# Scaling P's rows by their inverse sums on GpSimd instead of VectorE

**Profiler page.** How to read it: one execution, slowest core, us unless ns; L and a number is a source line. 1 busy time by engine, 2 the same in 40 slices (tenths; PEclk the granted TensorE clock), 3 DMA queues, 4 the chain that set the end, 5 groups by cost and what they waited for, 6 DMA issues and landing times.

```text
span 2360.6 us, 40001 instructions; the slowest of 8 cores (2350.5 to 2360.6 us)
## 1 busy us (share of the span) xinstructions
PE 2259.7 (96%) x15040; PEld 1370.6 (58%) x15040; DVE 959.1 (41%) x2066; ACT 625.4 (26%) x1014; POOL 236.8 (10%) x448
## 2 busy tenths in 40 slices
PE   3999999999999999999999889999999799999995
PEld 2888888865666666666666544444444544444442
DVE  0000000007767676767767723222333523333334
ACT  0000000006666666666666620000001400000003
POOL 1000000000100000000100101111111011111110
PEclk8999999999999999999999989999999899999998
DMA  9999999422232223222231239676675155655558
GB/s 155 167 168 170 170 171 167 84 36 39 41 51 37 37 37 46 46 37 37 37 48 27 36 65 172 116 116 116 116 118 80 24 83 82 82 82 83 82 80 292
DMA packets 78088, 214.49 MB, mean 91 GB/s; under 512 B 8784, under 2 KB 11984, under 8 KB 71376
## 3 DMA queue, kind: packets, MB, share of 16 engines
q0 software_dynamic: 63936, 174.19, 49.1%
q1 hardware_dynamic: 13968, 37.76, 5.2%
HBM read 369.30 MB, written 16.78 MB: 164 GB/s over the span
## 4 chain that ended last, share of the span: by engine, by line
PE 93%; DMA 3%; issue 1%; ACT 1%; DVE 1%; another core or an unknown queue 0%; POOL 0%; DVEq 0%; ACTq 0%; POOLq 0%
PE P L373 37%; PE P L338 19%; PE P L320 9%; PE P L323 9%; PE P L447 6%; PE P L468 5%; PE P L487 5%; DMA arena<-xs 2%; PE P L492 1%; PE P L426 1%; PE P L382 1%; DMA arena<-wt 1%; DMA arena<-wo 0%; PE P L412 0%; ACT arena L637 0%
## 5 line engine op out<-in xcount | busy, mean ns | idle before, releaser
L373 PE MATMUL P<-arena 128*128 128x512 bf16 x4096 | 904.1, 380 | 10.4 <-DMA arena<-wo 5.0
L373 PEld LDWEIGHTS P<-arena 128*128 128x128 bf16 x4096 | 401.1, 98 | 494.9 <-issue 19.6
L338 PE MATMUL P<-arena 128*128 128x512 bf16 x2048 | 500.0, 379 | 0.7 <-DVE arena L672 0.7
L590 ACT ACTIVATE arena<-arena 128x256 bf16<-128x256 f32 (+7 forms) x256 | 321.7, 1257 | 243.8 <-PE P L447 134.5
L338 PEld LDWEIGHTS P<-arena 128*128 128x128 bf16 x2048 | 200.4, 98 | 204.5 <-issue 0.9
L779 DVE TENSOR_TENSOR arena<-P,arena 128x512 f32<-128x512 f32 x128 | 88.4, 691 | 537.8 <-PE P L382 273.1
L320 PE MATMUL P<-arena 128*128 128x256 bf16 x1984 | 223.4, 274 | 7.8 <-DMA arena<-xs 7.8
L447 PEld LDWEIGHTS P<-arena 128*128 128x128 bf16 x2304 | 157.3, 98 | 116.8 <-issue 44.8
L323 PE MATMUL P<-arena 128*128 128x256 bf16 x1984 | 221.6, 272 | 0.0
L672 DVE CAST arena<-P 128x256 bf16<-128x256 f32 x64 | 27.2, 425 | 465.4 <-PE P L323 416.6
L320 PEld LDWEIGHTS P<-arena 128*128 128x128 bf16 x1984 | 194.9, 98 | 31.4 <-issue 8.0
(11 more groups left out here) (54 smaller groups left out, 1186.5 us busy)
## 6 DMA issues: line engine op xcount, KB each, us to landing
arena<-xs POOLq DMA_DIRECT2D x31, 2048.0 KB, 45.5
arena<-wq POOLq DMA_DIRECT2D x128, 256.0 KB, 7.8
arena<-wt POOLq DMA_DIRECT2D x128, 256.0 KB, 4.3
arena<-wo POOLq DMA_DIRECT2D x120, 256.0 KB, 3.9
arena<-xo SPq DMA_DIRECT2D x64, 256.0 KB, 6.5
out<-arena SPq DMA_DIRECT2D x16, 1024.0 KB, 11.3
arena<-wkv POOLq DMA_DIRECT2D x4, 1024.0 KB, 23.8
arena<-xs POOLq DMA_DIRECT2D x4, 512.0 KB, 26.1
```

What stands on the lines that cost most here:

```text
L338: mm = t.matmul(out, wq[h % 2][:, kc * 128:(kc + 1) * 128], xm[:, 2 * hf:2 * hf + 2, kc, :], start=(kc == 0), stop=(kc == DC - 1))
L373: mm = t.matmul(bank[j], ctx[:, kc, i * 128:(i + 1) * 128], w, start=(kc == 0), stop=last)
L590: sc.activation(dst[:, 0:n], src[:, 0:n], AF.Exp, bias=mx[:, col:col + 1], scale=-1.0, accum_out=ls[:, col:col + 1]).then_inc(S["a_exp"], 1)
```

**Timings so far.**

| | us |
|---|---|
| time, median of 2 runs | 2594.2 (2386.98 and 2801.43) |
| time of the profiled execution | 2362.78 |
| its span on the slowest core | 2360.6 |
| TensorE busy in matmuls | 2259.7 (96%) |
| VectorE busy | 959.1 (41%) |
| of it, scaling of P (L711, x256) | 132.2 |
| ScalarE busy | 625.4 (26%) |
| GpSimd busy, issuing DMAs | 236.8 (10%) |

**Task.**

```python
weights = jax.nn.softmax(scores * (1.0 / HD ** 0.5), axis=-1)
ctx = jnp.einsum('bhqk,bhkd->bhqd', weights, v)
x = _layernorm(x + jnp.dot(ctx, Wo) + bo)
...
x = _layernorm(x + base + lora_out)
```

**Change tried.** The scaling of P by the inverse sums moves from VectorE to GpSimd, and TensorE's transposes wait for GpSimd's semaphore. VectorE keeps the inverses. GpSimd runs through the 64 steps in order; the loads of Wq for head h, formerly issued as soon as the head before the last was done, now stand behind classes 0 and 1 of the odd steps, and the early loads of Wo behind the classes of steps 58 and 59.

```diff
@@ -171,7 +171,7 @@
             + [f"xr{i}" for i in range(QTS)]
             + ["t_kv", "t_q", "t_s", "t_p", "t_pv", "t_g", "t_w", "t_t", "t_h",
                "a_kv", "a_q", "a_exp", "a_p", "a_ctx", "a_h", "a_sd", "a_y", "a_t",
-               "v_ini", "v_kv", "v_s", "v_l", "v_p", "v_pt", "v_n", "v_x", "v_r", "v_bn", "v_mv", "v_rs", "v_nm", "v_y", "v_t"]
+               "v_ini", "v_kv", "v_s", "v_l", "g_p", "v_pt", "v_n", "v_x", "v_r", "v_bn", "v_mv", "v_rs", "v_nm", "v_y", "v_t"]
         )
         S = {n: es.enter_context(nc.semaphore(n)) for n in names}
 
@@ -240,18 +240,33 @@
                         wq_piece(g, i - 26, c)
             g.wait_ge(S["t_kv"], 4 * NXT)
             g.dma_start(out=mask, in_=d_mask).then_inc(S["mask"], 16)
-            for h in range(2, H):
+            for h in (2, 3):
 
                 g.wait_ge(S["t_q"], 2 * (h - 2) + 2)
                 for c in range(4):
                     wq_piece(g, h, c)
-
-            g.wait_ge(S["t_q"], 62)
-            for u in range(NE):
-                g.wait_ge(S["t_s"], 6 * 58 + u)
-                for k in range(2):
-                    g.dma_start(out=early[u][:, 512 * k:512 * k + 512],
-                                in_=d_wo[0][:, 2 * u + k, :]).then_inc(S["we%d" % u], 16)
+            for d in range(64):
+                sb, ss = step_tiles(d)
+                for cls in range(4):
+                    n = (2 * ss + 2) * 128 if cls % 2 == 0 else (2 * sb + 2) * 128
+                    p = p_small[cls // 2] if cls % 2 == 0 else p_big[cls // 2]
+                    col = (d % 2) * 4 + cls
+                    g.wait_ge(S["v_l"], 4 * d + cls + 1)
+                    g.tensor_scalar(p[:, 0:n], p[:, 0:n], li[:, col:col + 1], None,
+                                    ALU.mult).then_inc(S["g_p"], 1)
+                    if d % 2 == 1 and d <= 55 and cls < 2:
+
+                        h = (d + 7) // 2
+                        g.wait_ge(S["t_q"], 2 * (h - 2) + 2)
+                        wq_piece(g, h, 2 * cls)
+                        wq_piece(g, h, 2 * cls + 1)
+                    if d in (58, 59):
+
+                        u = 4 * (d - 58) + cls
+                        g.wait_ge(S["t_q"], 62)
+                        for k in range(2):
+                            g.dma_start(out=early[u][:, 512 * k:512 * k + 512],
+                                        in_=d_wo[0][:, 2 * u + k, :]).then_inc(S["we%d" % u], 16)
 
             g.wait_ge(S["t_pv"], 128)
             for u in range(NE, UNITS):
@@ -436,7 +451,7 @@
             def turned(d, g):
                 cls, k0, nk = groups(d)[g]
                 p = p_small[cls // 2] if cls % 2 == 0 else p_big[cls // 2]
-                t.wait_ge(S["v_p"], 4 * d + cls + 1)
+                t.wait_ge(S["g_p"], 4 * d + cls + 1)
                 if g == 0 and d >= 1:
                     t.wait_ge(S["v_pt"], 3 * d)
                 elif 1 <= g <= 3:
@@ -701,15 +716,6 @@
                 v.wait_ge(S["a_exp"], 4 * d + cls + 1)
                 v.reciprocal(li[:, col:col + 1], ls[:, col:col + 1]).then_inc(S["v_l"], 1)
 
-            def normed(d, cls):
-                sb, ss = step_tiles(d)
-                hh = cls // 2
-                n = (2 * ss + 2) * 128 if cls % 2 == 0 else (2 * sb + 2) * 128
-                p = p_small[hh] if cls % 2 == 0 else p_big[hh]
-                col = (d % 2) * 4 + cls
-                v.wait_ge(S["v_l"], 4 * d + cls + 1)
-                v.tensor_scalar_mul(p[:, 0:n], p[:, 0:n], li[:, col:col + 1]).then_inc(S["v_p"], 1)
-
 
             def turned_out(d, g):
                 cls, k0, nk = groups(d)[g]
@@ -727,14 +733,10 @@
                     inverse(d - 1, 2)
                 shifted(d, 1)
                 if d >= 1:
-                    normed(d - 1, 2)
                     inverse(d - 1, 3)
                 shifted(d, 2)
-                if d >= 1:
-                    normed(d - 1, 3)
                 inverse(d, 0)
                 shifted(d, 3)
-                normed(d, 0)
                 if d >= 1:
                     turned_out(d - 1, 3)
                 shifted(d, 4)
@@ -742,13 +744,10 @@
                 if d >= 1:
                     turned_out(d - 1, 4)
                 shifted(d, 5)
-                normed(d, 1)
                 if d >= 1:
                     turned_out(d - 1, 5)
             inverse(63, 2)
-            normed(63, 2)
             inverse(63, 3)
-            normed(63, 3)
             for g in (3, 4, 5):
                 turned_out(63, g)
             v.wait_ge(S["ini"], 16)
```

**Effect.** Change in run time: +1.7%.

The change makes the kernel slower by 1.7%: the ratio of the times is 1.017, 95% interval 1.0142 to 1.0199 (median 2405.04 us over 11 runs, against 2362.53 us over 10 runs of before). Some executions of these kernels have the cores of one die at a lower clock and are longer, here up to 2801 us; ratios are of the other runs, and a median told beside one is of all runs.

A forecast was written before the change was run, and what follows sets the result against it. TensorE was taken to set the pace. From 2375 us, the middle of 2387 and 2363 us, zero for the steady steps and minus 2 us for the last steps gave 2373 us, range 2350 to 2425 us.

The forecast's parts named there:

- TensorE bounds the steady steps, VectorE's time is off the path: Steady steps: TensorE busy 100.00 of 100 us, VectorE 69.80; the 2.1 us a step taken from VectorE counts for nothing.
- The slack of 6.27 us for the longest scaling, between the inverse and the transposes: Second big class: inverse done at 914.05 us, transposes start at 920.32 us, allowing GpSimd 3.1 ns a column for 2048 columns.
- The sum of zero for the steady steps: Steps with Q products: GpSimd expected to stay under 3.1 ns a column, so the change adds zero there.
- The last steps, without Q products: Steps 59 to 63: VectorE's copies up to 0.5 us sooner, GpSimd's latency taking some back; minus 2 us, give or take 8.
- The strongest way to slower: All 64 steps: at 3.5 ns a column GpSimd takes 16.1 us a step against 13.3, adding 179 us, about 2555 us.
- The estimate beside the sum: GpSimd's scaling of 2048 columns: 3.1 us, from the Trainium skill's 1.8 cycles an element at 1.2 GHz, not from the trace.

**Why the prediction was wrong.**

The prediction said no change within 2%, 2373 us, and held that the steady steps (those with Q products, 0 to 58) would cost nothing. The kernel became 1.7% slower, 2405.04 against 2362.53 us. The measured time lay within the range given (2350 to 2425 us) and in the class within 2%, but the loss is clear of the measurement's uncertainty and was not forecast. That it fell inside the range is luck: the prediction priced a GpSimd that sets the pace at 2555 us, far outside of it.

**The main cause.** The move makes GpSimd the engine that sets the pace of the attention steps. Its four scalings take 12.7 us a step and its load issues 1.1 us, together 13.8 us, where a steady step took 13.4 us before and 13.75 us after; GpSimd was 99.77% busy between 900 and 1000 us, and TensorE fell from 100.00 to 97.36%. With the scalings of the small classes (256 to 1024 columns) back on VectorE and the long ones left on GpSimd, GpSimd was 75.62% busy, TensorE 99.98%, and the kernel took about 2372 us in its four fastest runs (1.0052 of the time before). With each scaling split in two, so 256 more GpSimd instructions on the same columns, it took 2463.59 us. With Wq loaded by one DMA per head in place of four, TensorE was at 99.87% and the kernel took 2384.08 us. With the loads in their new places and all scaling on VectorE it took 2369.97 us. So neither the scaling nor the issues alone fill a steady step; their sum does.

**TensorE bounds the steady steps, VectorE's time is off the path.** Right. VectorE's busy time from 560 to 1300 us fell from 521.21 to 417.95 us, and nothing was gained by it there.

**The slack of 6.27 us for the longest scaling, between the inverse and the transposes.** Right as far as it went: 2048 columns took 5.43 us, inside the slack, and in the run with only the long scalings on GpSimd TensorE waited for GpSimd nowhere from 560 to 1260 us, so this latency costs nothing in the steady steps; in the last steps, with less slack, TensorE waited 1.6 us for it in all.

**The sum of zero for the steady steps.** This is the step that failed. The prediction took the latency of one instruction as the test and read from it a limit of 3.1 ns a column. The limit that counts is the sum of a whole step: 13.4 us, less 1.1 us for the issues which GpSimd had in the old trace already (8.50 us in 100), over 4608 columns is 2.67 ns, all told. The measured mean was 12.7 us / 4608 = 2.76 ns. The prediction did form such a sum, but only as the way to a slower kernel, at an assumed 3.5 ns, and left out the issues. The last Q matmul started 33.2 us later than before; less 8.6 us for the late load of the last head (see below) that is 24.6 us lost to this step of the prediction, 22 of them from 0.38 us in each of 59 steps.

**The new places of the loads.** Not priced at all. The load of Wq for the last head, issued at once before and now in two halves behind two scalings, lands late, and TensorE waits 8.9 us for it once. With the loads moved and the scaling left on VectorE the same wait was 6.6 us, and the last Q matmul came 8.6 us later than before; the time of that run, 2369.97 us, has an interval that holds no change, so it is the trace that shows it.

**The last steps, without Q products.** Forecast at minus 2 us, they cost 8.6 us (92.2 us from the last Q matmul to the last matmul with V, against 83.6 us). With only the long scalings on GpSimd they took 84.3 us, so it is again GpSimd's sum, 12.7 us a step and the issues of Wo; no run parts these two. VectorE's relief bought nothing that shows.

**The strongest way to slower.** The mechanism was this one, its size was not: at an assumed 3.5 ns a column GpSimd needed 16.1 us a step and the kernel 2555 us; measured were 2.76 ns a column with the fixed part, and 2405 us.

**The estimate beside the sum.** The prediction set beside its sum an estimate of 3.1 us for 2048 columns, from the Trainium skill, GPSIMD Engine Reference, section 3.1 (1.8 cycles an element, at 1.2 GHz, as the best case of a tight loop). The trace disagrees: 5.43 us, 2.52 ns a column and 0.27 us fixed. The measurement decides. By the same figure the scaling of a step would be an estimated 7 us, with room to spare.

**What to carry to other kernels.**

When work moves to an idle engine, test it twice: the latency of one piece against the slack at its place, and the sum of everything that the engine does in one period, what it did before included, against the length of the period. With 12.7 us added to 1.1 us in a period of 13.4 us, the latency test passed and the sum did not. And when an engine that issues loads is put into the order of other work, look for the one load whose distance to its use is shorter than that of the rest; here it was the last head's, and it cost 8 us once.

**What the runs showed of the hardware.**

- GpSimd scales 128 x 2048 bf16 in place by a scalar per partition in 5.43 us, where VectorE took 0.75 us for the same instruction: a ratio of 7. The price was the same line in all kernels (5429, 5440 and 5437 ns), whether GpSimd was 75 or 100% busy, so it is not a matter of load.
- In the changed kernel GpSimd did not slow VectorE: VectorE's copies took a mean of 558 ns after and 556 ns before, its long reductions 1222 ns in both. The trace agrees with the Trainium skill, SBUF — State Buffer, "Who interferes with whom", by which VectorE instructions with at most one SBUF input, outside the modes that use two ports, do not contend with GpSimd. The page of the profile shows that VectorE's frequent instructions left in these steps read PSUM, with at most one operand in SBUF.
- It was not so where VectorE too scaled bf16 in SBUF, in the run with only the long scalings on GpSimd. A scaling of 1024 columns that VectorE began while GpSimd was scaling took 2.07 us, until 0.28 us after GpSimd's end, and not 0.48 us as in the kernel before; most of those of 512 columns that began so took 0.56 us in place of 0.35 us. So the move can hold up what is left on VectorE, though in the steady steps of this run it cost TensorE nothing. From the timeline of that run:

```profile
1380.75 3.52 POOL L256 TENSOR_SCALAR arena<-arena 128x1280 bf16<-128x1280 bf16 x1 [2.12 <-DVE arena L718]
...
1382.48 2.07 DVE L727 TENSOR_SCALAR arena<-arena 128x1024 bf16<-128x1024 bf16 x1
```

- The issue of a load took GpSimd 556 ns for 256 KB and 574 ns for 1024 KB: between these sizes it is paid by the piece, not by the byte.
- After the wait for the last head TensorE's first matmuls were slower, four of 512 columns in 1.87 us in place of 1.03 us. In the run with the loads alone the granted clock was 0.50, the level of 1.2 GHz, from 1274 to 1282 us, after TensorE had stood still since 1270.9 us; from 1260 to 1340 us it was 0.94 in the mean, against 1.00 before.
